# A new order of turns for every engine in the tile part of a vision transformer kernel

## The chip, the cores and the metric

The kernel runs on one core of a Trainium2 chip. The metric is the device time of one execution in microseconds (us), as the median of repeated runs. The engines are named as in the profile: PE is TensorE's matmul stream and PEld its weight loads, DVE is VectorE, ACT is ScalarE, POOL is GpSimd and SP is SyncE, which here issues DMAs only. All times in this document are us unless ns is written.

## The reference, cut to what matters

Thirty-two images of 3x128x128 become 64 patch tokens of width 192 each. They pass a tokenizer block with local attention, get a class token in front (65 tokens), pass an attention that keeps only the 26 largest of 65 scores in each row, and end in a mixture of experts (128 experts, 6 for each token, at most 192 pairs of an expert) with a shared expert beside it.

```python
x = einsum('bchpwq,dcpq->bhwd', xp, patch_w) + patch_b          # patches
x = _layernorm(x, ln_g, ln_b) + _sinusoidal_pe(N, D)            # h0
y = sparse_attn(ff(x)) + x                                      # ff0, attention 0, h1
h = ff(y) + y                                                   # ff1, h2
h = concatenate([cls_tok, h], axis=1)
attn_weights = einsum('bhqd,bhkd->bhqk', q, k) * scale          # q, k, v from _layernorm(h)
kth = top_k(attn_weights, 26)[0][..., -1:]
attn = softmax(where(attn_weights >= kth, attn_weights, min))
h = h + (attn @ v) @ W_proj + b_proj                            # h3
x = _layernorm(h); sig = sigmoid(x @ Wg.T)
topk_idx = top_k(sig + e_bias, 6); topk_w = 2.5 * normalised sig
routed = scatter_add(w * (silu(g) * u) @ W_down)                # each expert over its list
shared = silu(x @ Wsg) * (x @ Wsu) @ Wsd
return h + routed + shared
```

## The kernel before, in words

**Tiling.** The 2048 patch tokens are 16 tiles of 128 tokens (2 images each), and the 32 class tokens make a 17th. A tile passes through stages, which are Python generators, one for each stage, tile and engine:

- `patches`: patch embedding on PE (12 matmuls, L903), bias on DVE (L1518), layer norm on DVE (statistics L1312 and L1315, then the Newton steps L1282 to L1302) and on POOL (L1778 subtracts and scales, L1781 multiplies by the gain); `positions` on POOL adds the position table (L1788) and so makes h0.
- `tokens`: the first feed-forward (L696/L697 up, L703 down), its output on DVE (L1530), transposes (L686/L687), q, k and v (L714/L715), scores (L732, the "s0" of the text), softmax, output and h1 (L1545).
- `second_ff`: the second feed-forward, h2.
- `keys_queries`: layer norm (ending in L1322 on DVE), transposes, q, k, v and scores of the second attention (L1534 takes their maximum on DVE, L1537 subtracts it).
- `top_keys`: on DVE four rounds of MAX8 (L1575) and MATCH_REPLACE8 (L1589) over 13 heads, then one operation over all of them (L1601, called "the mask" below, 128x845); then POOL multiplies the exponentials by it (L1829, L1832, L1834).
- `weigh`: softmax times v, projection, h3; `routers`: third layer norm and the router's logits; `routes`: sigmoid on DVE (L1415 adds one, L1418 takes the reciprocal, L1421 adds the bias), the six experts and their weights.
- `shared`: the shared expert, in five turns on PE, four "up" (L866/L867) and a "down" (L872); tanh on ACT (L1165), products on DVE (L1401, L1404), in nine turns there.
- `class_keys`: once, at the start, key and value of the class token (PE L882 to L891) and small tables that DVE casts (L1496 to L1506).

When all tiles are through, the lists of tokens of each expert are made, and a loop over experts runs from about 732 us to the end. The change leaves that loop alone.

**What sets the order.** Each engine executes its instructions strictly in the order in which they were written. `interleave(engine, ...)` (L290) reads a table of words `ORDER[engine]` (L45 to L286): a word such as `patches3*2` lets the engine's generator of stage `patches`, tile 3, run on to its second next `yield`. So the table decides what stands behind what in each engine's stream, and a turn whose operand is not there holds back all that is written behind it. Semaphores carry the dependences between engines.

**Loads.** SP issues the loads at the start in its own order: the weights of the tokenizer and the attention (L621 and around), between them the patches `b_xp<-in_xp` of each tile (384 KB). The table for SP holds the same words before and after.

Of the kernel before, what the change touches and what calls it, by code (L numbers as in the profile page):

```python
# [51 lines left out]
        keys_queries6 routes4*2 patches8*2 positions8 routes4*3 top_keys6 tokens7 tokens8 top_keys6
        keys_queries7 routes5*3 patches9*2 positions9 routes5 top_keys7 routes5 tokens8 tokens9 top_keys7
        keys_queries8 routes6*2 patches10*2 positions10 routes6*3 top_keys8 tokens9 tokens10 top_keys8
        keys_queries9 routes7*3 patches11*2 positions11 routes7 top_keys9 routes7 tokens10 tokens11 top_keys9
        keys_queries10 routes8*2 patches12*2 positions12 routes8*3 top_keys10 tokens11 tokens12 top_keys10
        keys_queries11 routes9*3 patches13*2 positions13 routes9 top_keys11 routes9 tokens12 tokens13 top_keys11
        keys_queries12 routes10*2 patches14*2 positions14 routes10*3 top_keys12 tokens13 top_keys12 tokens14
        routes11*2 keys_queries13 routes11 patches15*2 positions15 routes11*2 top_keys13 tokens14 top_keys13
        tokens15 routes12*5 patches16*2 keys_queries14 positions16 top_keys14 tokens15 top_keys14 tokens16  # L60
        keys_queries15 tokens16 top_keys15*2 routes13*5 keys_queries16 routes14*5 top_keys16*2 routes15*5
# [3 lines left out]
        patches1*10 class_keys1*15 patches2 class_keys1*2 patches2 class_keys1 patches2 class_keys1 patches2  # L65
        class_keys1 patches2*2 class_keys1 patches2*3 tokens1 patches2 tokens1*4 patches3*10 tokens1*2
        patches4*10 tokens1*3 tokens2*4 second_ff1*4 tokens2 second_ff1 keys_queries1*10 tokens2*4 top_keys1*6
        tokens2 top_keys1*7 second_ff2 top_keys1*3 second_ff2*2 tokens3 second_ff2 top_keys1 tokens3*2 top_keys1
        tokens3 second_ff2 top_keys1 keys_queries2 top_keys1 keys_queries2 tokens3 keys_queries2 top_keys1
        keys_queries2 top_keys1 keys_queries2 top_keys1 keys_queries2 top_keys1 keys_queries2 top_keys1  # L70
        keys_queries2*2 top_keys1 keys_queries2 top_keys1*6 tokens3 top_keys1 tokens3 top_keys1*3 top_keys2*6
        tokens3 top_keys2 tokens3 top_keys2 weigh1 top_keys2 weigh1 top_keys2*2 tokens3 top_keys2*4 weigh1
        top_keys2*3 tokens4 top_keys2*2 tokens4*2 routers1 tokens4 second_ff3 top_keys2 second_ff3*2 routers1
        second_ff3 tokens4 top_keys2 routers1 top_keys2 routers1 top_keys2 routers1 second_ff3 routers1
        keys_queries3 routers1 keys_queries3 top_keys2 keys_queries3 routers1 keys_queries3 routers1
        keys_queries3 routers1 keys_queries3 top_keys2 keys_queries3 top_keys2 keys_queries3 top_keys2
        keys_queries3 top_keys2 keys_queries3 top_keys2*3 tokens4 top_keys2 tokens4 top_keys2*2 routes1
        top_keys2 routes1*2 patches5 routes1 patches5 routes1 patches5 routes1 patches5 routes1 patches5 routes1
        patches5 routes1 patches5 routes1 patches5 tokens4 patches5 tokens4 patches5 top_keys3*10 shared1 weigh2
        top_keys3 weigh2 tokens4 top_keys3*4 shared1 top_keys3 weigh2 top_keys3*3 tokens5 top_keys3 routers2  # L80
        top_keys3 tokens5*2 routers2 tokens5 second_ff4 top_keys3 routers2 second_ff4*2 routers2 second_ff4
        tokens5 top_keys3 routers2 top_keys3 routers2 top_keys3 routers2 top_keys3 second_ff4 routers2
        keys_queries4 routers2 keys_queries4 routers2 keys_queries4 top_keys3 keys_queries4 top_keys3
        keys_queries4 top_keys3 keys_queries4 top_keys3 keys_queries4 top_keys3 keys_queries4 top_keys3
        keys_queries4 top_keys3 keys_queries4 top_keys3*2 shared1 top_keys3 tokens5 routes2 tokens5 routes2
        shared1 routes2*4 patches6 routes2 patches6 routes2 patches6 routes2 patches6 routes2 patches6*6
        tokens5*2 top_keys4*10 shared1 weigh3 top_keys4 weigh3 tokens5 top_keys4*4 shared1 top_keys4 weigh3
        top_keys4*3 tokens6 top_keys4 routers3 top_keys4 tokens6*2 routers3 tokens6 second_ff5 top_keys4
        second_ff5*2 routers3 second_ff5 tokens6 routers3 top_keys4 routers3 top_keys4 routers3 top_keys4
        routers3 top_keys4 second_ff5 routers3 keys_queries5 routers3 keys_queries5 routers3 keys_queries5  # L90
        top_keys4 keys_queries5 top_keys4 keys_queries5 top_keys4 keys_queries5 top_keys4 keys_queries5
        top_keys4 keys_queries5 top_keys4 keys_queries5 top_keys4 keys_queries5 top_keys4*2 shared1 top_keys4
        tokens6 routes3 tokens6 routes3 shared1 routes3*4 patches7 routes3 patches7 routes3 patches7 routes3
        patches7 routes3 patches7*6 tokens6*2 top_keys5*10 shared1 top_keys5*3 weigh4 top_keys5 weigh4 tokens6
        top_keys5*6 shared2 top_keys5 weigh4 top_keys5 routers4 top_keys5 routers4 top_keys5 tokens7 routers4
        top_keys5 routers4 top_keys5 tokens7*2 routers4 tokens7 second_ff6 routers4 top_keys5 second_ff6*2
        routers4 second_ff6 tokens7 routers4 top_keys5 routers4 top_keys5 routers4 second_ff6 top_keys5
        keys_queries6 top_keys5 keys_queries6 top_keys5 keys_queries6 top_keys5 keys_queries6 top_keys5
        keys_queries6 top_keys5 keys_queries6 top_keys5 keys_queries6 shared2 keys_queries6*3 routes4*2 tokens7
        routes4 tokens7 patches8 routes4 patches8 routes4 patches8 routes4 patches8 routes4 patches8 routes4  # L100
# [234 lines left out]
def tower_kernel(nc, a, out):  # L335
# [4 lines left out]
    with ctx:  # L340
# [203 lines left out]
        def S(name):  # L544
            return named[name]
# [1203 lines left out]
        def _(pool):  # L1749
# [22 lines left out]
            def noted(name, s):  # L1772
                return seen[name, s]
# [209 lines left out]
```

## Time and profile before

| | us |
|---|---|
| median of 3 runs | 918.73 (918.19 to 920.47) |
| span of the profiled execution | 934.0 |
| PE busy in it | 829.8 (89%) |
| DVE busy in it | 708.0 (76%) |
| ACT busy in it | 344.4 (37%) |
| POOL busy in it | 282.1 (30%) |

The profile is of one execution, recorded by the chip's profiler; its span is 15.3 us longer than the median of the runs. The page gives no other time of that execution than its span. Names of lines and tiles in it are those of the kernel's source. In a timeline row the first number is the start, counted from the start of the span, and the second the duration; what stands in brackets is the idle time of the engine before the instruction and the one that ended it.

### The profile page before, as it was taken

The page shows a single profiled execution, that of the slowest core. Times are in us where ns is not written, and L with a number is a line of the kernel's source. Part 1 is how long each engine was busy: PE and PEld are TensorE (multiplying, and loading weights), DVE is VectorE, ACT ScalarE, POOL GpSimd, SP SyncE. Part 2 cuts the span into 40 slices and gives each one's busy share as a digit, 9 for nine tenths or more (in the row PEclk, how much of TensorE's full clock was granted, in tenths as well). Part 3 has the DMA queues.
Part 4 walks back from the last instruction along what each step waited for, and adds up shares of the span by engine and source line. Part 5 has one row for each costly group of instructions (what it writes and reads, how often), then busy time and mean ns, then how long its engine had stood idle before and what let it go on. Part 6 is the DMA issues. An engine that isn't in the chain of part 4 may idle for free.

```text
span 934.0 us, 22043 instructions
## 1 busy us (share of the span) xinstructions
PE 829.8 (89%) x7539; PEld 734.0 (79%) x7539; DVE 708.0 (76%) x3681; ACT 344.4 (37%) x971; POOL 282.1 (30%) x354
## 2 busy tenths in 40 slices
PE   3687899899899899899899999998998999999993
PEld 2576688788788888888899989988877777777762
DVE  4446899999899899899998987777665556565562
ACT  0335553544545544544545444422211122222221
POOL 7111212412412303313213131121120355554553
PEclk7889999999999999999999999999987899998997
DMA  8500010101101101101101100010111566565651
GB/s 237 134 18 1 2 40 9 39 19 36 29 17 36 30 17 37 30 11 42 30 11 39 31 19 11 26 36 20 41 36 48 133 172 158 145 146 134 152 123 27
DMA packets 50277, 54.23 MB, mean 58 GB/s; under 512 B 9013, under 2 KB 43579, under 8 KB 50156
## 3 DMA queue, kind: packets, MB, share of 16 engines
q1 hardware_dynamic: 41228, 43.89, 16.5%
q0 software_dynamic: 6352, 7.62, 4.7%
q10 hardware_dynamic: 2608, 1.60, 0.7%
q8 instruction: 47, 0.77, 0.4%
q14 instruction: 42, 0.34, 0.1%
HBM read 42.40 MB, written 10.69 MB: 57 GB/s over the span
## 4 chain that ended last, share of the span: by engine, by line
PE 44%; DVE 39%; issue 5%; ACT 5%; SPq 3%; DVEq 1%; DMA 1%; POOL 1%; POOLq 0%; ACTq 0%
DVE b_arena L1589 10%; PE p_big L1041 5%; PE p_big L1046 4%; SPq L621 3%; DVE b_top_a L1575 3%; PE p_big L732 3%; PE p_big L696 3%; PE p_big L697 3%; DVE b_top_d L1575 2%; PE p_shared L866 2%; PE p_small L703 2%; PE p_shared L867 2%; DVE b_top_b L1575 2%; DVE b_top_c L1575 2%; PE p_shared L872 2%
## 5 line engine op out<-in xcount | busy, mean ns | idle before, releaser
L696 PE MATMUL p_big<-b_xT,b_ff1a 128*128 128x128 f32 x384 | 76.8, 283 | 1.2 <-ACT b_xT L1071 1.2
L697 PE MATMUL p_big<-b_xT,b_ff1b 128*128 128x128 f32 x384 | 75.8, 280 | 0.0
L1864 POOL DMA_INDIRECT b_arena<-x_rows,b_index x44 | 43.5, 988 | 102.0 <-DVE b_index L1657 95.3
L1041 PE MATMUL p_big<-b_xeT,b_arena 128*116 128x192 f32 x320 | 64.5, 346 | 0.6 <-ACT b_xeT L1179 0.6
L1071 ACT COPY b_xT<-p_small 128x256 f32<-128x256 f32 x96 | 35.1, 380 | 79.0 <-PE p_small L687 78.8
L1798 POOL TENSOR_TENSOR b_arena<-b_kY,b_mask_k 64x256 f32<-64x256 f32 x16 | 9.8, 610 | 178.1 <-ACT b_kY L1096 178.1
L732 PE MATMUL p_big<-b_arena,b_q_blk 128*128 128x256 f32 (+3 forms) x256 | 49.3, 335 | 15.8 <-ACT b_q_blk L1103 15.8
L696 PEld LDWEIGHTS p_big<-b_xT,b_ff1a 128*128 128x128 f32 x384 | 61.0, 198 | 2.5 <-ACT b_xT L1071 2.5
L1829 POOL TENSOR_TENSOR b_arena<-b_arena 128x768 f32<-128x768 f32 x16 | 27.0, 1687 | 116.3 <-DVE b_arena L1601 116.3
L1041 PEld LDWEIGHTS p_big<-b_xeT,b_arena 128*116 128x116 f32 x320 | 52.1, 185 | 11.5 <-issue 10.8
L697 PEld LDWEIGHTS p_big<-b_xT,b_ff1b 128*128 128x128 f32 x384 | 60.0, 197 | 0.0
L732 PEld LDWEIGHTS p_big<-b_arena,b_q_blk 128*128 128x128 f32 x256 | 41.0, 190 | 24.1 <-issue 12.6
L903 PE MATMUL p_small<-b_patch_w,b_xp 128*128 128x192 f32 x192 | 37.9, 351 | 17.9 <-DMA b_xp<-in_xp 11.6
L903 PEld LDWEIGHTS p_small<-b_patch_w,b_xp 128*128 128x128 f32 x192 | 34.0, 206 | 19.1 <-DMA b_xp<-in_xp 12.1
L1728 DVE SCALAR_TENSOR_TENSOR b_hid<-b_hid,p_big 116x384 f32<-116x384 f32 x20 | 11.1, 554 | 49.3 <-ACT b_hid L1249 38.4
L1640 DVE TENSOR_TENSOR b_arena<-b_iota_b,b_slot_twice 128x1536 bf16<-128x1536 bf16 (+1 forms) x46 | 46.0, 1003 | 0.8
L1165 ACT ACTIVATE b_th<-p_shared 116x256 f32<-116x256 f32 x46 | 17.7, 385 | 75.2 <-PE p_shared L867 75.2
L1589 DVE MATCH_REPLACE8 b_arena<-b_top_c,b_arena 128x65 f32<-128x65 f32 x208 | 41.6, 209 | 0.0
L1589 DVE MATCH_REPLACE8 b_arena<-b_top_b,b_arena 128x65 f32<-128x65 f32 x208 | 41.3, 211 | 0.2 <-issue 0.2
L1589 DVE MATCH_REPLACE8 b_arena<-b_top_a,b_arena 128x65 f32<-128x65 f32 x208 | 41.1, 211 | 0.3 <-issue 0.3
L866 PE MATMUL p_shared<-b_xT_late,b_wsga 128*116 128x128 f32 x184 | 37.0, 283 | 2.1 <-DVE b_inner L1404 1.8
L1120 ACT ACTIVATE b_arena<-b_arena 128x768 f32<-128x768 f32 (+1 forms) x32 | 28.2, 880 | 25.9 <-DVE b_arena L1537 18.7
(393 smaller groups left out, 2538.0 us busy)
## 6 DMA issues: line engine op xcount, KB each, us to landing
b_arena<-in_w_gate_up SPq DMA_DIRECT2D x20, 464.0 KB
b_arena<-in_w_down SPq DMA_DIRECT2D x20, 336.0 KB
b_xp<-in_xp SPq DMA_DIRECT2D x16, 384.0 KB, 3.1
b_arena<-in_w_gate_up SPq DMA_DIRECT2D x40, 116.0 KB
xT_rows<-b_xmT SPq DMA_DIRECT2D x16, 128.0 KB, 1.9
b_xT_late<-xT_rows SPq DMA_DIRECT2D x16, 128.0 KB, 2.5
h_rows<-b_h SPq DMA_DIRECT2D x16, 96.0 KB, 1.6
x_rows<-b_xm SPq DMA_DIRECT2D x32, 48.0 KB, 2.0
```

Source lines behind the costliest of these rows:

```text
L696: mm(o, ff1a[:, c * 128:(c + 1) * 128], xTa[s][:], start=True, stop=False)
L697: last = mm(o, ff1b[:, c * 128:(c + 1) * 128], xTb[s][:], start=False, stop=True)
L732: last = mm(big[s][:, g, at:(4 + 2 * m) * keys], q_blk[s][:, m, g, :], k[:, g, :, :].rearrange("p j k -> p (j k)"), start=True, stop=True)
L866: mm(o, wa[:, c * SC:(c + 1) * SC], xa, start=True, stop=False)
L903: last = mm(small[2][:, 0:D], xp[:, c, :], patch_w[:, c, :], start=(c == 0), stop=(c == KC - 1))
L1041: mm(big[r][0:SC, bank, j * CAP:(j + 1) * CAP], w_gu[s][:, c:c + SC], xeT[s][:, 0, :], start=(j == 0), stop=False)
L1046: last = mm(big[r][0:SC, bank, j * CAP:(j + 1) * CAP], w_gu_late[s][rows, c:c + SC], xeT[s][rows, 1, :], start=False, stop=(j == 1))
L1071: cp((xT[s] if to is None else to)[:, 0:256].rearrange(both, t=128)[:, :, 0:rows], small[s][:, 0:256].rearrange(both, t=128)[:, :, 0:rows] ...
L1575: last = V.max(top[:, 8 * h:8 * h + 8], src[:, h * NKEY:(h + 1) * NKEY])
L1589: last = V.match_replace(work[:, h * NKEY:(h + 1) * NKEY], top[:, 8 * h:8 * h + 8], src[:, h * NKEY:(h + 1) * NKEY], -3e38)
L1640: tt(hot[s][:, tiles, 0:CAP].rearrange(pairs, two=2), iota_b[:].rearrange("p (c two) -> p c two", two=2).unsqueeze(1).to_broadcast(shape), ...
L1864: G.indirect_dma_start(xg[s][0:rows, h, :], None, x_rows[:, :], bass.IndirectOffsetOnAxis(index[s][0:rows, h:h + 1], 0)).then_inc(S(f"gath ...
```

## The change

The five tables of words change for POOL, DVE, ACT and PE; SP's keeps its order. One line of PE's table at its start, before and after:

```diff
-        patches1 patches2 class_keys1*2 tokens1*6 patches3 tokens1*2 patches4 tokens1*4 tokens2 second_ff1
+        patches1 patches2 tokens1*3 patches3 tokens1*4 class_keys1 patches4 class_keys1 tokens1*5 tokens2
...
```

In POOL's stream the turns of `patches` and `routes` alternate one by one from tile 5 on, and two waits are added in `patches`; `gathers` gets one more `yield`, so that its waiting part is a turn of its own:

```diff
             def patches(v):
                 yield "normal"
+                if v > 1:
+                    pool.wait_ge(pool_step, noted("n0_scaled", 3))
                 pool.wait_ge(S("n0_rstd"), v)
                 gts(norm0[:], patch_x[:], mv[3][:, 0:1], rstd[3][:], op0=ALU.subtract, op1=ALU.mult).then_inc(S("n0_norm"), 1)
                 yield
+                if v > 1:
+                    pool.wait_ge(S("h0_ready"), v - 1)
                 pool.wait_ge(S("n0_norm"), v)
                 gt(patch_n[:], norm0[:], ln_g[:], ALU.mult).then_inc(pool_step, note("n0_scaled", 3))
...
                 last.then_inc(S("hot_cleared"), 1)
+                yield
                 pool.wait_ge(S("x_stored"), 64 * TILES + 64)
```

The kinds and numbers of operations stay as they are. The shared experts' turns shift a little against the tiles: of PE's 85 such turns 21 stood ahead of the 12th tile's `keys_queries` and 24 stand there now, 54 stood ahead of the 16th tile's and 52 do now. Line numbers of the kernel after are 11 higher for all that the text names on PE, DVE and ACT (L903 is L914, L1601 is L1612).

PE at the start, between the first tile's "up" and its queries. Before, "down" (L703), the transposes of its output and then the third tile's patches (L903) stand in this order:

```order
24 L696 MATMUL p_big<-b_xT,b_ff1a 128x128
25 L697 MATMUL p_big<-b_xT,b_ff1b 128x128
26 L703 MATMUL p_small<-b_ff,b_hid 128x192 x6
27 L686 MATMUL p_small<-b_ident,b_norm 128x128
28 L687 MATMUL p_small<-b_ident,b_norm 128x128
29 L903 MATMUL p_small<-b_patch_w,b_xp 128x192 x6
30 L714 MATMUL p_big<-b_xT,b_wqk0a 128x128
```

The same place after (L914 is the patches, L714 is now "down", L725 the queries):

```order
14 L707 MATMUL p_big<-b_xT,b_ff1a 128x128
15 L708 MATMUL p_big<-b_xT,b_ff1b 128x128
16 L914 MATMUL p_small<-b_patch_w,b_xp 128x192 x6
17 L714 MATMUL p_small<-b_ff,b_hid 128x192 x6
18 L697 MATMUL p_small<-b_ident,b_norm 128x128
19 L698 MATMUL p_small<-b_ident,b_norm 128x128
20 L725 MATMUL p_big<-b_xT,b_wqk0a 128x128
```

The third tile's patches moved ahead of the first tile's "down" and its transposes.

PE a little later, after the queries and keys of tile 1 (L893 to L902 are the class token's matmuls, which stood in rows 2 to 11 before, ahead of tile 1's first transpose). After:

```order
29 L733 MATMUL p_small<-b_wv0b,b_xT 64x96 x2
30 L893 MATMUL p_small<-b_ident,b_norm 128x32
31 L894 MATMUL p_small<-b_ident,b_norm 128x32
32 L914 MATMUL p_small<-b_patch_w,b_xp 128x192 x6
33 L898 MATMUL p_small<-b_cxTa,b_wqk1a 128x1
34 L899 MATMUL p_small<-b_cxTb,b_wqk1b 128x1
35 L898 MATMUL p_small<-b_cxTa,b_wqk1a 128x1
```

The class token's matmuls and the fourth tile's patches moved in between tile 1's values and its scores.

DVE around the mask of a middle tile. Before (L1601 the mask, L1296 to L1322 the layer norm of `keys_queries` of the next tile, L1404 a product of the shared expert, L1415 and L1418 of `routes`):

```order
833 L1601 TENSOR_TENSOR b_arena<-b_arena,b_top_d 128x845
834 L1296 SCALAR_TENSOR_TENSOR b_newton<-b_rstd,b_scaled 128x1
835 L1404 TENSOR_TENSOR b_inner<-b_th,p_shared 116x2x128
836 L1299 SCALAR_TENSOR_TENSOR b_newton<-b_newton 128x1
837 L1302 SCALAR_TENSOR_TENSOR b_rstd<-b_newton,b_rstd 128x1
838 L1322 TENSOR_SCALAR b_norm<-b_h,b_mv,b_rstd 128x192
839 L1415 TENSOR_SCALAR b_sig<-b_sig 128x128
```

After, at the corresponding place (L1310 was L1299, L1313 was L1302, L1333 was L1322, L1612 the mask, L1529 the patches' bias, L1426 was L1415):

```order
676 L1310 SCALAR_TENSOR_TENSOR b_newton<-b_newton 128x1
677 L1586 MAX b_top_d<-b_arena 128x8 x3
678 L1313 SCALAR_TENSOR_TENSOR b_rstd<-b_newton,b_rstd 128x1
679 L1586 MAX b_top_d<-b_arena 128x8
680 L1333 TENSOR_SCALAR b_norm<-b_h,b_mv,b_rstd 128x192
681 L1612 TENSOR_TENSOR b_arena<-b_arena,b_top_d 128x845
682 L1529 TENSOR_TENSOR b_patch_x<-p_small,b_patch_b 128x192
683 L1426 TENSOR_SCALAR b_sig<-b_sig 128x128
```

The layer norm moved from behind the mask to before it, and `routes` and the patches of the next tile now follow it.

## Rows read from the trace of the kernel before

**Rows 1.** The page: the span and PE's busy time
```profile
span 934.0 us, 22043 instructions
PE 829.8 (89%) x7539; PEld 734.0 (79%) x7539; DVE 708.0 (76%) x3681; ACT 344.4 (37%) x971; POOL 282.1 (30%) x354
```

**Rows 2.** Stretches: window and length, busy by engine, clock, DMA share, GB/s
```profile
150.00:500.00 350.00, 323.84 (x3007) 299.49 (x3007) 329.51 (x1912) 169.78 (x492) 91.78 (x140) 1.00 0.10 29
276.20:348.50 72.30, 66.53 (x627) 61.31 (x627) 68.41 (x397) 35.38 (x103) 19.66 (x30) 1.00 0.09 27
500.00:700.00 200.00, 190.28 (x1696) 175.32 (x1694) 155.06 (x858) 68.26 (x196) 41.20 (x67) 0.99 0.09 26
```

**Rows 3.** Waits in 150 to 500: total, times, longest
```profile
PE p_big L732 <- ACT b_q_blk L1103: 10.9, 14, 1.1
...
PE p_small L686 <- DVE b_norm L1322: 6.3, 4, 1.6
```

**Rows 4.** Timeline of DVE around two masks
```profile
276.19 1.03 DVE L1601 TENSOR_TENSOR b_arena<-b_arena,b_top_d 128x845 f32<-128x845 f32 x1
278.01 1.03 DVE L1415 TENSOR_SCALAR b_sig<-b_sig 128x128 f32<-128x128 f32 x1
...
304.68 0.15 DVE L1299 SCALAR_TENSOR_TENSOR b_newton<-b_newton 128x1 f32<-128x1 f32 x1
...
309.55 1.04 DVE L1601 TENSOR_TENSOR b_arena<-b_arena,b_top_d 128x845 f32<-128x845 f32 x1
310.97 1.63 DVE L1299 SCALAR_TENSOR_TENSOR b_newton<-b_newton 128x1 f32<-128x1 f32 x1
...
313.34 0.22 DVE L1415 TENSOR_SCALAR b_sig<-b_sig 128x128 f32<-128x128 f32 x1
```

**Rows 5.** Timeline of POOL behind the same two masks
```profile
277.40 1.56 POOL L1829 TENSOR_TENSOR b_arena<-b_arena 128x768 f32<-128x768 f32 x1 [3.99 <-DVE b_arena L1601]
...
310.76 1.82 POOL L1829 TENSOR_TENSOR b_arena<-b_arena 128x768 f32<-128x768 f32 x1 [1.41 <-DVE b_arena L1601]
```

**Rows 6.** Timeline of PE at the transposes behind a mask
```profile
241.25 0.33 PE L686 MATMUL p_small<-b_ident,b_norm 128*128 128x128 f32 x1 [1.57 <-DVE b_norm L1322]
```

**Rows 7.** Chain of waits at the start: start, us, what
```profile
25.80 8.99 SPq L621
...
35.49 5.73 DMA b_xp<-in_xp
...
41.27 2.22 PE p_small L903 x12
```

**Rows 8.** Timeline of PE in the first tile
```profile
20.15 3.76 PE L903 MATMUL p_small<-b_patch_w,b_xp 128*128 128x192 f32 x12 [9.99 <-DMA b_xp<-in_xp]
...
29.29 0.48 PE L686 MATMUL p_small<-b_ident,b_h 128*128 128x128 f32 x1
...
36.49 2.22 PE L703 MATMUL p_small<-b_ff,b_hid 128*128 128x192 f32 x12 [1.63 <-DVE b_hid L1333]
39.27 0.33 PE L686 MATMUL p_small<-b_ident,b_norm 128*128 128x128 f32 x1 [0.56 <-DVE b_norm L1530]
...
46.87 1.55 PE L732 MATMUL p_big<-b_arena,b_q_blk 128*128 128x256 f32 x8 [1.23 <-ACT b_q_blk L1103]
48.25 2.12 PE L903 MATMUL p_small<-b_patch_w,b_xp 128*128 128x192 f32 x12
51.33 0.87 PE L747 MATMUL p_big<-b_ident,b_arena 128*128 128x128 f32 x6 [0.96 <-ACT b_arena L1120]
```

**Rows 9.** Stretches of the start: columns as in rows 2
```profile
19.00:24.00 5.00, 3.85 (x14) 3.62 (x14) 1.55 (x9) 0.00 (x0) 0.00 (x0) 0.57 0.82 199
...
23.84:29.29 5.45, 3.67 (x19) 2.66 (x18) 0.29 (x1) 2.83 (x12) 0.00 (x0) 0.77 0.93 202
41.00:46.00 5.00, 4.37 (x40) 4.06 (x40) 2.05 (x8) 1.58 (x7) 0.64 (x1) 1.00 0.26 82
```

**Rows 10.** Timeline of DVE: the first tile's h1
```profile
57.11 0.36 DVE L1545 TENSOR_TENSOR b_h<-p_small,b_h 128x192 f32<-128x192 f32 x1 [2.89 <-PE p_small L808]
```

More of the change, by code:

```diff
@@ L52 @@
[L52 to L61, printed above, removed]
+        patches1*2 positions1 patches2*2 positions2 patches3 tokens1 patches3 patches4 positions3 tokens1
@@ L70 @@
[L70 to L74, printed above, removed]
@@ new lines @@
+        top_keys7 keys_queries8 top_keys7 keys_queries8 top_keys7 keys_queries8 top_keys7 keys_queries8
+        top_keys7 keys_queries8 top_keys7 keys_queries8 top_keys7 keys_queries8 top_keys7 keys_queries8
+        top_keys7 patches10 routes6 patches10 routes6 tokens9 patches10 tokens9 patches10 routes6 patches10
+        routes6 patches10 routes6 patches10 routes6 patches10 routes6 patches10 routes6 patches10 routes6
+        shared3 routes6 shared3 top_keys8*9 tokens9 top_keys8 tokens9 weigh7 top_keys8 weigh7 top_keys8*2
@@ L192 @@
+        class_tile16*3 shared14 class_tile16 shared14 class_tile16*2 routes16*5 shared14 routes16*5 shared15
+        route16 shared15 route16*2 shared15 route16 shared15 route16*2 ranks16 route16 shared15 route16 shared15
+        route16 shared15*2 ranks16*5 shared16 shared15 shared16 ranks16*2 shared16*2 ranks16*2 shared16*2
+        ranks16 shared16 ranks16 shared16 ranks16 shared16 ranks16 shared16*2 ranks16*2 shared16*2 ranks16*2
+        shared16 ranks16 shared16*2 ranks16*3 shared16*2
     """,
@@ L238 @@
+        shared12*2 weigh15 stores12 shared13*4 weigh16*2 routers15*2 shared14 weigh16 stores13 shared14*3
+        routers16*2 router16 stores14 shared15 router16 shared15*3 shared16 stores15 shared16*7 stores16
         first_rows17 stores17
@@ new lines @@
+        second_ff12 tokens13 second_ff12*2 tokens13*2 second_ff12*2 routers10 tokens13 shared5 routers10
+        tokens13 patches14 keys_queries12 tokens13 keys_queries12 shared5 keys_queries12 tokens13 shared6
+        weigh11*2 tokens13 weigh11 shared6 weigh11 tokens13 weigh11 tokens13 shared6 second_ff13 tokens14
+        second_ff13 tokens14*2 routers11 second_ff13 routers11 tokens14*2 second_ff13*2 tokens14 shared6
+        tokens14 patches15 keys_queries13 tokens14 keys_queries13 shared6 keys_queries13 tokens14 shared7
@@ L286 @@
+        shared13 weigh16 shared14 class_tile16 shared14*2 routers16*2 shared14 class_tile16 shared15
+        class_tile16 shared15*3 ranks16 shared16 shared15 ranks16 shared16*2 ranks16 shared16 ranks16 shared16*2
+        ranks16 shared16*2 ranks16 shared16*2 ranks16
     """,
```

417 lines of the change are left out of this document (211 added, 206 removed).

## The prediction

> **What bounds the kernel now.** I read the page first. PE is busy for 829.8 of 934.0 us [rows 1], so the kernel as a whole is bound by PE, and what an order of turns can win is PE's idle time, 104 us in all. The stretches come next, to see where it lies. In the steady tile part from 150 to 500 PE is busy for 323.8 of 350, idle for 26.2, and DVE is busy for 329.5, idle for 20.5: both are nearly full, and DVE a bit more so. The pattern repeats every two tiles: from the mask at 276.19 to the second mask after it there are 72.3 us, with PE busy for 66.5 and DVE for 68.4 [rows 2, 4]. From 500 to 700 PE is idle for 9.7 [rows 2]. Since both engines have to be passed by each pair of tiles, DVE's 68.4 is a floor of today's instructions: at most 3.9 us a pair, and 350/72.3 = 4.8 pairs in the stretch. Then the waits of that stretch: PE waits 10.9 for the masked queries that ACT writes (L1103) ahead of the scores L732, and 6.3, in four pieces, for the layer norm's result that DVE writes (L1322) [rows 3]. Last the chain of waits, for the start: it runs on SP's queue, which stands still for 8.99 us on a load of weights, goes over the patches' load (35.49, 5.73 long) and ends in the third tile's patch matmuls at 41.27 [rows 7], and from there in tile 1's scores at 46.87 [rows 8].
>
> **Start: tile 1 is queued behind a load.** Before, "down", the transposes of its output and then the third tile's patches stand on PE in this order; "down" ran at 36.49 and the transposes at 39.27, ahead of the wait for the load. In the new order the third tile's patches stand in front of both. SP's queue is unchanged, so the patches arrive at 41.27 as before [rows 7]. What now comes behind them and came before them is:
>
> - "down", 2.22; from its end to the start of the transposes DVE's turn, 39.27 - 36.49 - 2.22 = 0.56; the transposes and ACT's copy, together about 0.9 (from 39.27 the next operation but for the load would have begun near 40.2, by 0.33 + 0.27 + 0.3 of rows like it). Sum 3.7.
> - The class token's matmuls, from tile 1's front to between its values and its scores: they took 5.45 from 23.84 to 29.29, with PE busy for 3.67 at a granted clock of 0.77, the rest a wait for ACT's copy [rows 9]. I take 3.67 x 0.77 = 2.8 at full clock, and the copy's wait of 1.8 is partly covered by the fourth tile's patches, which stand between.
> - The fourth tile's patches, 2.12 [rows 8], less the 1.23 that the scores waited for ACT and that they cover: +0.9.
> - The clock. Behind 9.99 us of idle the first tile's twelve patch matmuls took 3.76, and the stretch had a clock of 0.57, near the lower of the two levels (1.2 of 2.4 GHz); the third tile's took 2.12 to 2.22 in a stretch at 1.00 [rows 7 to 9]. In the new order PE has done tile 1's "up" by about 31 (it begins 5.45 earlier, as the class token's matmuls are gone from ahead) and then idles for some 10 us until 41.27. So the third tile's patches begin slow: +1.5.
>
> Together 3.7 + 2.8 + 0.9 + 1.5 = 8.9: scores at 55.8 instead of 46.87, and h1, which came 57.11 - 46.87 = 10.2 after them [rows 8, 10], at 66. What the change wins at the front (tile 1's "up" 5.45 earlier) ends in the wait. The chain already passed through 41.27, so no slack takes the delay up. Bounds: +7, if the class token's matmuls cost only 1 and half of the clock's loss falls on matmuls that wait anyway; +10.5, if the copy's 1.8 is not covered. Below zero it can't be as long as the load comes at 41.27. I take **+9**.
>
> **Middle: the layer norm ahead of the mask.** Behind a mask, POOL multiplies by it (L1829, 1.56 and 1.82), and a small DVE operation that meets it is stretched: L1299 took 1.63 at 310.97 and ended with L1829 at 312.6, where it took 0.15 at 304.68. At the mask before, 276.19, it was L1415 that took 1.03 instead of 0.22 [rows 4, 5]. Where L1299 is hit, the layer norm is late and PE's transposes wait, 1.57 at 241.25 [rows 6], four such times in the stretch, 6.3 in all [rows 3]. In the new order the layer norm ends before the mask, so these 6.3 go. What is late next is L1415, which stands two places behind the mask in every second tile now: a stretch of about 1.3 (1.63 less 0.15 less what L1529 covers) on DVE, as before in kind, but on `routes`, for which PE doesn't wait at once. The Trainium skill, in "SBUF — State Buffer", section "SBUF: two separate sides", has it that DVE and GpSimd share a port which whoever starts first holds for the whole instruction. By that rule the operation behind the mask is held up wherever it stands and the stretch only changes its victim, which would leave DVE's busy time as it is and take off PE's 6.3 alone; the ends of L1299 and L1829, 0.02 apart, agree.
>
> The wait for L1103 (10.9 in 14 pieces) meets scores that stand directly behind the queries. The new order puts the patches (twelve matmuls, 2.1) between queries and scores of the first attention; the second attention's queries and scores are adjacent in every second tile, and the outputs' transposes and projections of the first are adjacent in all. I count half of the 10.9 as gone, 5.4, and as new (by the wait of 1.23 at 46.87 [rows 8], the dearest of its kind) 1.1 in each of 4.8 pairs, 5.3. Net of waits: 6.3 + 5.4 - 5.3 = 6.4. Before 150 the pattern is the same for two tiles, after 500 for some, with waits that are smaller (9.7 idle in 200 [rows 2]): nothing more for it. Floor: DVE's 68.4 a pair allows 3.9 x 4.8 = 18.7 at most. Bounds: 0, if DVE sets the pace and its busy time doesn't change, to -16 (10.9 + 6.3 less 1, all of both waits). I take **-6**.
>
> **The two waits on POOL.** L1778 and L1781 wait for the tile before to be through with the same buffers. They are satisfied long before in steady state, since the tile before is some 36 us (half of 72.3) ahead, and POOL is busy 19.7 of 72.3 [rows 2]. At the start the tiles come closer, but POOL is followed by `positions` of a tile that PE needs later. Cost 0, bounds 0 and +1, in the start.
>
> **End of the tile part.** PE has two shared turns more left after the last tile's queries: PE-bound at 190.3 of 200 [rows 2], it does them anyway, and in a stretch with idle time they may fill it. I take **-1**, bounds -3 and +3.
>
> **Sum.** 9 - 6 + 0 - 1 = +2. The span of the profiled execution is 934.0 and the median of the runs 918.73; the terms are differences and I add them to both alike: 936.0 as a profile, 918.7 + 2 = **920.7** as the median. Its own range is 917 to 925.
>
> **Rivals.**
>
> - *The steady part wins all of it.* If PE's waits for ACT and DVE (17.2 [rows 3]) nearly all go and the early tiles give a share too, the middle is worth 16: 918.7 + 9 - 16 = 911.7. For it: patches between queries and scores, the layer norm before the mask, POOL's turns alternating so that no operation waits behind a long one. Against it: DVE at 68.4 of 72.3 has itself to lose its idle time, as it has to be at 98% then.
> - *The steady part wins nothing and the start costs* (slower). DVE is what sets the pace between masks, and the stretched L1415 stands in front of the maximum of the scores (L1534) now, so that the 1.3 is paid in each second tile instead of hidden; the new adjacencies eat what L1103 gave. Then 918.7 + 9 - 0 to -2 = 926. It decides where DVE's idle time per pair stays at or above 3.9. For it: DVE is fuller than PE in all of 150 to 500. Against: PE's four waits of 1.6 fall on the pair's path.
> - *The start is absorbed.* If the load of the third tile's patches lands earlier (SP's queue standing still for 8.99 depends on what else moves), PE doesn't wait, and the delay is that of the 3.7 + 2.8 shifted in front of nothing: near 0. With -6 and -1: 911.7 to 912. Against it: SP's order is the same, and its queue stood still on a load of weights, not on PE.
>
> **Chances.** Forecast 0.40; wins all 0.30; wins nothing 0.22; absorbed 0.08. A difference under 0.3% (2.8 us) can't be told from none here. The forecast's own spread of 917 to 925 lies in "same" for more than half (0.22), above it for 0.16 and below for 0.02; the first rival is faster for 0.28 and the same for 0.02, the second slower (0.22), the third faster for 0.06 and the same for 0.02. Faster 0.36, same 0.26, slower 0.38. The range is 910 to 929: it holds the first and the second rival's centres and the sum of the bounds of the start and the middle where they fall on one side (+10.5 and 0).
>
> **What would show it.** In the new profile: PE idle for about 10 us ahead of L914 at 41, released by the patches' load, with a clock below 1 behind it; tile 1's scores at 55 to 56 and its h1 near 66. Between 150 and 500: no wait of PE's transposes for L1333; a pair of masks 71 us apart; PE's idle time near 20 instead of 26.2; L1426 stretched behind each second mask and L1310 nowhere. It is wrong if the mask of the last tile comes earlier than before, as the start's 9 are then won back in the middle, or if the third tile's patches begin before 38.

## The result and the profile after

The kernel after takes 898.5 us in the median (896.17 to 899.03, 4 runs), the kernel before 919.6 in the same series; the ratio is 0.977, with an interval of 0.975 to 0.979. That is 21 us faster, where the prediction said 920.7 and 910 to 929. The time is outside the range, on the side of the first rival.

The page of the kernel after, its span and its busy times, against [rows 1]:

```profile
span 894.3 us, 22073 instructions
PE 810.4 (91%) x7539; PEld 725.9 (81%) x7539; DVE 684.2 (77%) x3681; ACT 345.0 (39%) x971; POOL 280.3 (31%) x354
```

The same 3681 DVE instructions are busy for 24 us less. (In e2, a run below with the old order from tile 2 on, they are busy for 705.8.) The next view shows stretches of the kernel after, with the columns of [rows 2]: from 150 to 500, one pair of masks, and the two stretches from the first mask to the 12th and from there to the 16th.

```profile
150.00:500.00 350.00, 337.89 (x3208) 314.67 (x3205) 325.16 (x1999) 180.75 (x523) 100.74 (x159) 1.00 0.10 29
280.10:348.35 68.25, 65.62 (x627) 61.00 (x626) 63.59 (x396) 35.52 (x103) 19.22 (x30) 1.00 0.10 28
116.80:489.60 372.80, 357.64 (x3408) 332.34 (x3409) 347.17 (x2152) 192.32 (x553) 101.99 (x156) 1.00 0.10 29
489.60:641.20 151.60, 147.99 (x1383) 140.49 (x1382) 129.77 (x776) 63.43 (x183) 33.11 (x51) 1.00 0.09 27
```

A pair of masks is 68.25 us instead of 72.3 [rows 2]. PE does its 627 matmuls in it as before and is idle for 2.6 instead of 5.8; DVE's 396 instructions are busy for 63.6 instead of 68.4. To see the whole tile part I took the start of every mask (L1601 before, L1612 after) from the timelines:

| mark (us) | before | after | difference so far |
|---|---|---|---|
| h1 of tile 1 | 57.1 | 67.2 | +10.1 |
| mask 1 | 106.2 | 116.8 | +10.6 |
| mask 4 | 204.0 | 211.8 | +7.8 |
| mask 8 | 348.4 | 348.4 | 0 |
| mask 12 | 494.0 | 489.6 | -4.4 |
| mask 16 | 656.7 | 641.2 | -15.5 |
| first matmul of the experts | 732.1 | 709.6 | -22.5 |

So the start lost 10, and the rest of the tile part won it back by mask 8 and much more behind it. The profiled execution of the kernel before was itself disturbed near its end: its experts took 186.9 from the start of their first matmul to the end of their last, at a granted clock of 0.96, where every other kernel here took 169.8 (the clock was 1.00 in e2 and in the kernel after), and that is why its span is longer than the median and its last row above isn't quite comparable. The run e2 has 70.9 from mask 16 to the experts, the kernel after 68.4. The sum is then +10.6 up to mask 1, -26.0 from there to mask 16 and -2.5 behind it, -17.9; marks are of one execution each, and runs of one kernel differ by 3 to 9 us, so it stands beside the -21 of the medians.

### The profile page after: what moved, and what is told of

Same layout as the page of the kernel before. It is cut to its first block, busy times and chain, and to the rows that moved or that the text cites. A ratio compares the mean times of both kernels' runs of the same rounds, so it can differ in the third digit from the quotient of the medians.

```text
span 894.3 us, 22073 instructions
## 1 busy us (share of the span) xinstructions
PE 810.4 (91%) x7539; PEld 725.9 (81%) x7539; DVE 684.2 (77%) x3681; ACT 345.0 (39%) x971; POOL 280.3 (31%) x354
## 4 chain that ended last, share of the span: by engine, by line
PE 75%; DVE 12%; ACT 5%; SPq 4%; issue 2%; DMA 1%; ACTq 0%; POOL 0%; DVEq 0%; POOLq 0%
PE p_big L1052 6%; PE p_small L714 5%; PE p_big L743 5%; PE p_big L707 4%; PE p_big L708 4%; PE p_shared L877 4%; PE p_shared L878 4%; PE p_big L1057 4%; SPq L632 4%; DVE b_arena L1600 3%; PE p_small L914 3%; PE p_shared L883 2%; PE p_big L725 2%; PE p_small L976 2%; PE p_big L726 2%
## 5 line engine op out<-in xcount | busy, mean ns | idle before, releaser
L914 PE MATMUL p_small<-b_patch_w,b_xp 128*128 128x192 f32 x192 | 41.0, 371 | 27.5 <-DMA b_xp<-in_xp 20.0
L1052 PE MATMUL p_big<-b_xeT,b_arena 128*116 128x192 f32 x320 | 62.3, 338 | 0.6 <-ACT b_xeT L1190 0.6
L914 PEld LDWEIGHTS p_small<-b_patch_w,b_xp 128*128 128x128 f32 x192 | 36.0, 216 | 29.6 <-DMA b_xp<-in_xp 20.8
L1052 PEld LDWEIGHTS p_big<-b_xeT,b_arena 128*116 128x116 f32 x320 | 50.1, 179 | 10.7 <-issue 10.0
L1844 POOL TENSOR_TENSOR b_arena<-b_arena 128x768 f32<-128x768 f32 x16 | 27.3, 1705 | 80.3 <-DVE b_arena L1612 80.3
L1651 DVE TENSOR_TENSOR b_arena<-b_iota_b,b_slot_twice 128x1536 bf16<-128x1536 bf16 (+1 forms) x46 | 46.1, 1004 | 0.8
L1586 DVE MAX8 b_top_a<-b_arena 128x8 f32<-128x65 f32 x208 | 28.3, 212 | 17.1 <-ACT b_arena L1125 17.1
L1739 DVE SCALAR_TENSOR_TENSOR b_hid<-b_hid,p_big 116x384 f32<-116x384 f32 x20 | 11.1, 554 | 34.5 <-ACT b_hid L1260 34.5
```

The costliest lines, as they stand in the source:

```text
L914: last = mm(small[2][:, 0:D], xp[:, c, :], patch_w[:, c, :], start=(c == 0), stop=(c == KC - 1))
L1052: mm(big[r][0:SC, bank, j * CAP:(j + 1) * CAP], w_gu[s][:, c:c + SC], xeT[s][:, 0, :], start=(j == 0), stop=False)
L1651: tt(hot[s][:, tiles, 0:CAP].rearrange(pairs, two=2), iota_b[:].rearrange("p (c two) -> p c two", two=2).unsqueeze(1).to_broadcast(shape), ...
```

## The experiments

The tables of turns of different engines can't be mixed freely, since a turn of one engine that is behind another's waits for ever. So each experiment moves turns from one of the two orders, and is compared by its median and by the times of its marks. The runs e2, e3 and e6, which have the old order in the middle, also hold the two new waits on POOL and the new `yield` of `gathers`. The medians of before in the four series were 919.1, 918.8, 917.7 and 919.7.

**e1 and e2: the start alone.** All engines have one order up to the second feed-forward of tile 1 and the other behind it. On PE, e1 against the kernel after:

```diff
-        patches1 patches2 tokens1*3 patches3 tokens1*4 class_keys1 patches4 class_keys1 tokens1*5 tokens2
+        patches1 patches2 class_keys1*2 tokens1*6 patches3 tokens1*2 patches4 tokens1*4 tokens2
         second_ff1 ...
```

> The kernel after, but with the old order of all engines up to the second feed-forward of tile 1 (tile 1's down and transposes ahead of the third tile's patches, class token's matmuls in front). Theory (the new start costs what the traces show, h1 of tile 1 at 67.2 instead of 57.1, and the rest of the tile part runs on at its own pace): about 10 us faster than the kernel after, 888 to 890. Rival (the later start is made up for in the first tiles, since engines then have less to do or idle less): within 3 us of the kernel after, 896 to 900.

Measured: 886.9 (886.7 to 889.4), ratio to before 0.965 (0.963 to 0.967).

> The kernel before, but with the new order of all engines up to the second feed-forward of tile 1. Theory: 10 us slower than the kernel before, 928 to 930. Rival (absorbed later): within 3 us of the kernel before, 916 to 922.

Measured: 930.7 (926.3 to 932.0), ratio 1.0125 (1.011 to 1.014). Both are on the theory's side, 1 us beyond its bounds, with 11.6 us each way: the start's cost is real, additive and nowhere absorbed. (By the marks e1 is 9.4 ahead of the kernel after at mask 1 and 9.6 at mask 16; of the 11.6 between the medians 2 lie within the spread of the runs.) PE in the kernel after:

```profile
31.43 0.63 PE L708 MATMUL p_big<-b_xT,b_ff1b 128*128 128x128 f32 x2
42.30 3.93 PE L914 MATMUL p_small<-b_patch_w,b_xp 128*128 128x192 f32 x12 [10.24 <-DMA b_xp<-in_xp]
46.07 2.11 PE L714 MATMUL p_small<-b_ff,b_hid 128*128 128x192 f32 x12
48.74 0.33 PE L697 MATMUL p_small<-b_ident,b_norm 128*128 128x128 f32 x1 [0.56 <-DVE b_norm L1541]
...
52.29 2.22 PE L914 MATMUL p_small<-b_patch_w,b_xp 128*128 128x192 f32 x12
...
56.44 1.57 PE L743 MATMUL p_big<-b_arena,b_q_blk 128*128 128x256 f32 x8
```

"Down" (L714) could have run at once; it stands behind patches that waited 10.24 for their load and then took 3.93 instead of 2.22 (granted clock 0.53 from 42.3 to 46.1, and 1.00 from 52.3 on), and tile 1's scores start at 56.4 instead of 46.9 [rows 8].

**e3: the norm ahead of the mask, in the kernel before.** On DVE:

```diff
-        ... top_keys5 keys_queries6 top_keys5(mask) keys_queries6 shared2 keys_queries6*3 routes4 ...
+        ... top_keys5 keys_queries6*5 top_keys5(mask) shared2 routes4 ...
```

> The kernel before, with one thing of the new order: on DVE the last four steps of the layer norm of keys and queries stand ahead of the mask in the four tile pairs (masks 5, 7, 9, 11) in which they stood behind it. Theory A (PE's four waits of 1.6 for that norm and L1299's stretch of 1.5 lie on the path): 4 x 1.5 to 4 x 3 = 6 to 12 us faster than before, 907 to 913. Rival B (L1415 and its neighbours, now right behind the mask, take the stretch over, and DVE sets the pace): within 3 us of before.

Measured: 916.5 (913.4 to 921.0, 10 runs), ratio 0.9975 (0.9954 to 0.9996): 2.6 us faster, inside the bound of Rival B. Gaps between masks that were 38.9 became 37.4, but those that were 33.4 became 34.4. DVE and POOL behind a mask of e3 (L1593 is the mask, L1407 the addition to the sigmoid, L1825 POOL's product):

```profile
312.58 0.38 DVE L1314 TENSOR_SCALAR b_norm<-b_h,b_mv,b_rstd 128x192 f32<-128x192 f32 x1
312.88 1.03 DVE L1593 TENSOR_TENSOR b_arena<-b_arena,b_top_d 128x845 f32<-128x845 f32 x1
313.83 0.41 DVE L1396 TENSOR_TENSOR b_inner<-b_th,p_shared 116x256 f32<-116x256 f32 x1
314.16 1.83 DVE L1407 TENSOR_SCALAR b_sig<-b_sig 128x128 f32<-128x128 f32 x1
...
314.08 1.82 POOL L1825 TENSOR_TENSOR b_arena<-b_arena 128x768 f32<-128x768 f32 x1 [2.39 <-DVE b_arena L1593]
```

Taking the norm away only moved the stretch to L1407, 1.83 instead of 0.22, ending with POOL's product.

**e4: the norm behind the mask, in the kernel after.** The reverse move, in 12 tiles.

```diff
-        ... keys_queries6 top_keys5 keys_queries6 top_keys5(mask) patches8 routes4 ...
+        ... top_keys5(mask) keys_queries6*3 patches8 routes4 ...
```

> The kernel after, with the last three steps of the layer norm of keys and queries behind the mask in every tile from the second mask to the 13th, as they stood before in every second. Theory A (what meets GpSimd's product behind the mask decides: the Newton steps are stretched by it, reciprocal, reduce and statistics are not): 12 tiles x (1.5 of stretch, and up to 1.5 of wait of PE) = 18 to 36 us slower than the kernel after, 916 to 934. Rival B (PE's own order, patches between queries and scores, gave the gain): under 6 us slower, 898 to 904.

Measured: 932.2 (930.4 to 933.1), 34 us above the kernel after and 13 above the kernel before: the number of Theory A, at its upper end. From mask 1 to mask 16 it is 556.4 instead of 524.5. In e4 (L1325 is the norm's last step, L1836 POOL's product; the last row is of the waits of PE from 118 to 518):

```profile
332.68 1.80 DVE L1325 TENSOR_SCALAR b_norm<-b_h,b_mv,b_rstd 128x192 f32<-128x192 f32 x1
...
332.55 1.81 POOL L1836 TENSOR_TENSOR b_arena<-b_arena 128x768 f32<-128x768 f32 x1 [2.17 <-DVE b_arena L1604]
...
PE p_small L689 <- DVE b_norm L1325: 18.3, 9, 3.5
```

The 34 us aren't the price of the stretch alone. L1325 is stretched at 11 of the 12 masks (1.52 to 1.80 instead of 0.38), 14.4 in all. The rest comes with the norm being later at all, which would cost something without any stretch: PE, whose order is fitted to an early norm, waits, and behind the wait of 2.55 that ended at 188.5 its clock was 0.50 from 190 to 193. So the run doesn't separate the neighbour from the place, and Rival B, that PE's own order gave the gain, isn't refuted by it.

**e5: two neighbours exchanged, in the kernel after.** `patches8 routes4 patches8 routes4` becomes `patches8*2 routes4*2` behind a mask, `routes3 shared1` becomes `shared1 routes3`.

> The kernel after, with two neighbouring turns of DVE exchanged behind each mask from the second to the eighth, so that adding one to the sigmoid (L1426) comes one operation later and meets GpSimd's product by the mask; nothing else moves, and PE waits for neither of the two. Theory A (what meets the product decides, and DVE sets the pace): 7 masks x 1.2 to 1.5 us = 8 to 11 us slower than the kernel after, 907 to 910. Rival B (DVE's time there lies in its slack, only the norm on PE's path counted in the run with the late norm): under 3 us, 897 to 901.

Measured: 900.6 (899.6 to 902.9), 2.1 above the kernel after, by its bounds Rival B. The traces say why. First the kernel after (L1844 is POOL's product), then e5:

```profile
314.84 1.03 DVE L1612 TENSOR_TENSOR b_arena<-b_arena,b_top_d 128x845 f32<-128x845 f32 x1
315.79 0.35 DVE L1529 TENSOR_TENSOR b_patch_x<-p_small,b_patch_b 128x192 f32<-128x192 f32 x1
316.06 0.21 DVE L1426 TENSOR_SCALAR b_sig<-b_sig 128x128 f32<-128x128 f32 x1
316.19 0.35 DVE L1323 BATCH_NORM_STATS2 b_stat<-b_patch_x 128x6 f32<-128x192 f32 x1
316.46 0.93 DVE L1429 RECIPROCAL b_sig<-b_sig 128x128 f32<-128x128 f32 x1
317.31 0.89 DVE L1545 TENSOR_REDUCE b_mx<-p_big 128x12 f32<-128x768 f32 x1
...
316.04 1.91 POOL L1844 TENSOR_TENSOR b_arena<-b_arena 128x768 f32<-128x768 f32 x1 [2.46 <-DVE b_arena L1612]
```

```profile
318.18 0.36 DVE L1321 BATCH_NORM_STATS2 b_stat<-b_patch_x 128x6 f32<-128x192 f32 x1
318.46 1.50 DVE L1424 TENSOR_SCALAR b_sig<-b_sig 128x128 f32<-128x128 f32 x1
319.99 0.95 DVE L1427 RECIPROCAL b_sig<-b_sig 128x128 f32<-128x128 f32 x1
...
283.50 0.21 DVE L1424 TENSOR_SCALAR b_sig<-b_sig 128x128 f32<-128x128 f32 x1
```

At four of the seven masks the addition took 0.21 as before: at masks 4 and 6 it began 0.02 behind the product's start (283.50, the product at 283.48), at mask 8 0.28 ahead of it, and at mask 3 it stood ahead of the mask itself. At masks 2, 5 and 7, where it began 0.3 to 0.4 behind the product's start, it took 1.29, 1.50 and 1.50. The gap to the next mask grew by 0.8 and 1.1 behind masks 5 and 7 (33.5 to 34.3 and 34.6) and not behind mask 2, so a stretch of 1.3 in the steady part costs 0.8 to 1.1. The run fits neither theory whole: the bound of Rival B holds because only three masks were changed, and at these the price is nearer to Theory A.

**e6: both moves, in the kernel before.** The norm ahead of the mask as in e3, and the addition to the sigmoid right behind it at masks 3 to 11:

```diff
-        ... top_keys6(mask) tokens8 routes5 tokens8 routes5 shared2 routes5 ...
+        ... top_keys6(mask) routes5 tokens8*2 routes5 shared2 routes5 ...
```

> The kernel before, with the layer norm of keys and queries ahead of the mask (as in the run with the early norm) and the addition to the sigmoid right behind the mask at masks 3 to 11, so that a reduce from PSUM, a product with PSUM or the reciprocal meets GpSimd's product. Theory A: the stretch is gone at nine masks, 5 x 0.8 + 4 x 1.5, and with it the wait of PE, up to 4 x 1.5: 10 to 16 us faster than before, 903 to 909. Rival B (the order behind the mask is worth little without the rest of the new order): 914 to 919, like the early norm alone.

Measured: 905.7 (904.4 to 907.0), ratio 0.987 (0.982 to 0.992), 13 us faster than before: Theory A. One pair of masks of e2, whose middle is that of the kernel before, and one of e6:

```profile
287.90:360.10 72.20, 66.44 (x626) 61.23 (x625) 68.31 (x397) 35.32 (x103) 19.64 (x30) 1.00 0.09 27
```

```profile
272.00:341.80 69.80, 66.27 (x626) 61.24 (x626) 66.07 (x397) 35.39 (x103) 19.82 (x30) 1.00 0.09 28
```

DVE is busy for 2.2 less with the same instructions, and the pair is 2.4 shorter. Of the 4.0 that a pair of the kernel after is shorter, these two moves of DVE make 2.4. All of it lies between masks 3 and 12; behind them, where e6 changes nothing, it takes 162.9 to mask 16, as e2 does with 162.8.

**e7: PE's patches later, in the kernel after.** `patches7 keys_queries5 tokens6 keys_queries5` becomes `keys_queries5 tokens6 keys_queries5 patches7`.

> The kernel after, with PE's patch matmuls of tiles 5 to 16 behind the second turn of keys and queries, nearer to where they stood before, so that they no longer stand between queries and scores of the first attention. Theory A (DVE's order gave the gain): up to 4 us slower than the kernel after, 897 to 903. Rival B (PE's waits for the masked queries were the path): 12 tiles x 0.7 to 1.1 = 8 to 13 us slower, 906 to 912.

Measured: 969.0 (966.9 to 969.5), 70 us slower than the kernel after, outside both. In the waits of e7 from 150 to 480 this stands:

```profile
DVE b_patch_x L1528 <- PE p_small L913: 46.8, 9, 6.1
```

DVE's table has the patches' bias right behind the mask, and all its work behind it waits for the moved matmuls, 5 us a tile. This says that the tables have to fit each other, and nothing about how much the patches' place on PE is worth by itself. That stays open.

**e8: POOL's product cut, in the kernel before.**

```diff
-                gt(a_pairs[...], weights[:, :, 0:6, 0:NP], kept[:, :, 0:6, 0:NP], ALU.mult)
+                g, j = (2, 6) if v == 1 else (1, 1)
+                gt(a_pairs[...][:, 0:g, 0:j, :], weights[:, 0:g, 0:j, 0:NP], kept[:, 0:g, 0:j, 0:NP], ALU.mult)
```

> The kernel before, with GpSimd's first product by the mask cut from 768 to 64 columns from the second tile on (the other columns keep the first tile's values, so the output is another and the lists of experts too; the time up to the last mask is what counts). Theory A: no long product behind the mask, so the stretch on DVE (12.8 us in the tile part) goes and PE's four waits with it: the stretch of time from the first mask to the last falls from 550.5 by 12 to 19. Rival B (the stretches lie in slack): it falls by less than 4.

Measured: from mask 1 to mask 16 536.6 us (105.0 to 641.5) instead of 550.5, 13.9 less: Theory A; the median is 902.9. The cut also lets POOL end 1.2 to 1.5 us earlier at each mask, which may have a share in it. With no long product behind the mask the step that took 1.63 takes what it needs:

```profile
303.22 0.15 DVE L1299 SCALAR_TENSOR_TENSOR b_newton<-b_newton 128x1 f32<-128x1 f32 x1
```

How large the stretches are in all can be estimated from the timelines of DVE between mask 1 and mask 16. I add up what single operations took above the median of their kind (all runs together), where that is over 0.3:

| kernel | stretches, us | mask 1 to mask 16, us |
|---|---|---|
| before | 17.2 | 550.5 |
| e3 | 19.0 | 548.9 |
| e6 | 8.3 | 539.8 |
| e8 | 4.4 | 536.6 |
| after | 6.2 | 524.5 |

In e6 and e8 the time falls with the stretches (10.7 for 8.9, 13.9 for 12.8). In the kernel after it falls by 26.0 for 11.0.

**e9, e10 and e12: a better start for the new order.** e1 is already 12 us faster than the kernel after. The third and fourth tiles' patches aren't needed by tile 1's chain, so I put more of what waits for loads behind tile 1.

```diff
 e9, PE:   patches1 patches2 class_keys1*2 tokens1*8 patches3 patches4 tokens1*4
 e10, PE:  patches1 patches2 tokens1*8 class_keys1 patches3 patches4 class_keys1 tokens1*4   (ACT: tokens1*8 class_keys1*3 tokens1*4)
 e12, PE:  patches1 patches2 tokens1*8 patches3 tokens1*4 patches4 class_keys1*2             (ACT: tokens1*12 class_keys1*3)
```

> The kernel of the run with the old start (886.9), with the third tile's patches behind tile 1's scores on PE, and on DVE behind the maximum and the subtraction. PE waited 1.56 for the load at 41.27 and did 2.2 of patches ahead of the queries. Theory (tile 1's chain sets when everything starts): h1 of tile 1 3 us earlier, total 883 to 885. Rival (the later patches delay tile 3 or 4 and it comes back): 886 to 888.

> The new order, with a start of its own: tile 1's up at once as in the kernel after, but down, queries and scores ahead of everything that waits for the third tile's load, class token and patches 3 and 4 behind the scores. Theory: tile 1's scores near 41 and its h1 near 51 to 52 instead of 67.2 (kernel after) and 56.4 (old start): 881 to 883. Rival (weights or tables loaded behind become the wait, or the first tiles make it even): 885 to 890.

Measured: 894.1 (891.3 to 894.4) and 893.8 (892.0 to 897.7), outside theory and rival in both, 7 us slower than e1, though the scores of e10 did begin at 40.9. First e9, then e10:

```profile
53.87 3.68 PE L909 MATMUL p_small<-b_patch_w,b_xp 128*128 128x192 f32 x12 [3.23 <-DMA b_xp<-in_xp]
```

```profile
40.88 1.55 PE L738 MATMUL p_big<-b_arena,b_q_blk 128*128 128x256 f32 x8 [1.24 <-ACT b_q_blk L1109]
47.87 3.74 PE L909 MATMUL p_small<-b_patch_w,b_xp 128*128 128x192 f32 x12 [3.06 <-DMA b_xp<-in_xp]
...
53.02 0.16 ACT L1199 COPY b_qcls<-p_small 128x2 f32<-128x2 f32 x1 [10.06 <-PE p_small L894]
...
54.97 0.86 ACT L1126 ACTIVATE b_arena<-b_arena 128x768 f32<-128x768 f32 x1
```

Two new waits of the kind that the change itself had made. The fourth tile's patches wait 3.1 to 3.2 for their load, in front of the rest of tile 1, and then take 3.7 instead of 2.2; and on ACT, in e10, a copy for the class token waits 10.06 for matmuls that PE does behind those patches, with tile 1's exponentials (L1126) queued behind the copy.

> The new order with a start in which tile 1 runs through before anything that waits: on PE its down, queries and scores, then patches 3 (their load had landed at 41 to 42), the rest of tile 1, and only then patches 4 and the class token's matmuls; on ACT the class token's copies behind all of tile 1's turns, as they held its exponentials for 10.06 in the run before. Theory: scores near 41, h1 near 51 to 52, first mask near 102 instead of 107.3 (old start), total 881 to 883. Rival (what now comes behind h1, class token's copies on DVE and patches 4, delays tile 2 and the first mask as much): 885 to 888, first mask at 106 or later.

Measured: 885.0 (883.7 to 886.1), ratio 0.963 (0.961 to 0.965). The marks are those of the theory, the total is at the edge of the rival. h1 of tile 1 came at 49.8 instead of 56.4 in e1, the first mask at 102.6 instead of 107.3; but the interval of the ratio overlaps with that of e1 (0.963 to 0.967), so that 2 us between the two aren't shown. Both beat the kernel after, by 11.6 and 13.5 us.

**e11: a filler in PE's remaining wait.** In tiles 4, 6 and 8 `keys_queries4*2 tokens5` and the shared turn behind it became `keys_queries4 shared1 keys_queries4 tokens5`, in the kernel of e10.

> The kernel of the run before this one, with a shared expert's turn of PE moved between queries and scores of the second attention in tiles 4, 6 and 8, where PE waits 1.33 for the masked queries. Theory (PE's idle time is the path now): 3 x 1.3 = 4 us less than that run. Rival (the wait moves to the product that the moved turn covered): within 1.5 us of it.

Measured: 914.5 (910.8 to 918.4, 10 runs), 21 us slower than e10, outside both. In e11:

```profile
185.29 0.77 PE L872 MATMUL p_shared<-b_xT_late,b_wsga 128*116 128x128 f32 x2 [3.57 <-DVE b_inner L1410]
```

```profile
185.29:191.53 6.24, 6.24 (x32) 5.72 (x33) 0.00 (x0) 0.00 (x0) 2.33 (x6) 0.57 0.00 0
```

The wait of 1.3 was traded for one of 3.6, since the shared turn needs a product that DVE's table has later; and behind it PE ran at a clock of 0.57, so that the scores took 2.37 instead of 1.56, with the turn itself now in front of them. The gaps of those three tiles grew from 33.0 to 33.5 up to 39.6 to 40.4.

## Why the prediction was wrong

**The start** was right in place and near in size: the wait for the load came (10.24, forecast about 10), the scores at 56.4 (forecast 55.8), h1 at 67.2 (forecast 66), the slow patches cost 1.7 (forecast 1.5), and the whole is +10.1 at h1 against the term of +9. By the medians e1 and e2 price it at 11.6, a little above its bound of +10.5. The rival that it would be absorbed is refuted.

**The middle is the step that failed.** It was -6, with bounds of 0 and -16. Measured from mask 1 to mask 16 it is 524.5 instead of 550.5, -26.0; a pair of masks is 68.25 where 71 was forecast, and PE is idle for 12.1 of 150 to 500 where 20 was. The mask of the last tile comes earlier than before (641.2 against 656.7), which the prediction itself had named as the sign of being wrong. Four of its parts were wrong:

- "the stretch only changes its victim, which would leave DVE's busy time as it is". The trace of before had the counterexample, a reduce that ran on beside the product of 277.40 [rows 5] and took what it takes anywhere:

```profile
277.14 0.95 DVE L1534 TENSOR_REDUCE b_mx<-p_big 128x12 f32<-128x768 f32 x1
```

  This one began 0.26 ahead of the product, and neither was longer for the other. A reciprocal inside the product (532.55, 1.82 long) kept its time too:

```profile
532.78 0.94 DVE L1418 RECIPROCAL b_sig<-b_sig 128x128 f32<-128x128 f32 x1
```

  What meets the product decides. The new order begins the addition to the sigmoid before the product starts, or within 0.02 of it, and puts statistics, reciprocal, reduce and reads from PSUM next to it; e3 shows the victim changing, e6 and e8 show it gone (13 and 14 us). The Trainium skill, "SBUF — State Buffer", section "Who interferes with whom", states it so: a DVE instruction with at most one SBUF input outside the 2-port modes doesn't contend with GpSimd, a tensor_scalar can, a tensor_reduce on this chip never does. The traces agree: the tensor_scalar L1426 took 1.27 at mask 10 instead of 0.21, and the reduces that overlapped the product kept 0.89 to 0.95. I had used half of the rule, that the port is a lock, and left out which instructions ask for it.
- PE's waits. Of the 17.2 for ACT and DVE [rows 3] I let 10.7 stand: half of the 10.9 for the masked queries, and 5.3 of new ones. In the kernel after this is left from 150 to 500:

```profile
PE p_big L743 <- ACT b_q_blk L1114: 4.5, 4, 1.3
```

  None of the four is at scores of the first attention, so all of those waits are gone and not half. At the second attention there is 0.53 at 151 and 1.33 at 184, 252 and 321, and none later, where I had 1.1 in every pair. With the norm's 6.3 gone as forecast, 12.7 of the 17.2 are gone where I had 6.4.
- The floor. I took DVE's 68.4 a pair as fixed by the instructions. In the kernel after the same 396 instructions are busy for 63.6, and PE with 65.6 of 68.25 is now nearer to the bound. A busy time that holds time spent blocked is no floor.
- L1426 in every second mask, forecast as a new stretch of 1.3, took 0.21. I placed it by its rank behind the mask. It starts at 316.06 and the product at 316.04, as good as together, and it isn't stretched; one rank later, in e5, it is. A rank can't tell this, only the starts in a timeline can. (One such step, at mask 10, was stretched in the kernel after, 1.27.) Where it began 0.02 behind the product, at masks 2, 5 and 7, the product took 1.65, 1.91 and 1.91 instead of 1.55 and 1.82, so there it looks as if the product had waited. The start alone doesn't settle it either: at mask 15 a Newton step that also began 0.02 behind was stretched, where it takes 0.21 elsewhere.

```profile
607.85 1.83 POOL L1844 TENSOR_TENSOR b_arena<-b_arena 128x768 f32<-128x768 f32 x1 [23.00 <-DVE b_arena L1612]
607.87 1.82 DVE L1307 SCALAR_TENSOR_TENSOR b_newton<-b_rstd,b_scaled 128x1 f32<-128x1 f32 x1
```

What was right in it: PE's wait for the norm is gone from the steady part.

**The end of the tile part** was -1 and is larger: from mask 12 to mask 16 151.6 instead of 162.7. (These 11.1 are part of the 26.0.) But the kernel after has done 60 matmuls more before mask 12 (3408 against 3348 in e2 for the same stretch, in 15.2 us less) and does 55 fewer in the last one (1383 against 1438), where PE is idle for 3.6 of 151.6 (e2: 5.8 of 162.8). My reading is that the shared turns taken earlier fill time in which PE used to be idle; no run has these turns moved alone. I had read the two more turns left at the end and given no worth to the three more taken by mask 12.

**The two waits on POOL** were put at 0, and that holds: e2 has them with the old order from tile 2 on, and takes 550.8 from mask 1 to mask 16 where the kernel before, without them, takes 550.5.

**The chances.** The first rival, "the steady part wins all of it", had 0.30 and the sign; at 911.7 it was still 13 us short, as its -16 went no further than PE's two waits.

**What stays open.** The two DVE moves of e6 give 10.8 of the 15.0 up to mask 12 (376.9 from mask 1 to mask 12 instead of 387.8; the kernel after 372.9), and don't bear on the 11.1 behind it. That the other 15 of the 26.0 belong to the other moves together (patches between queries and scores on PE, the finer interleaving on DVE and POOL, the earlier shared turns) is only what is left over, and e7, meant to take PE's part out, changed too much. SP's table is among these moves too: it isn't quite the same, as `fetches6`, `fetches7` and `fetches8` stand a few words earlier and `routers15` later. In that rest, the same 5301 matmuls from mask 1 to the experts are busy on PE for 567.1 us in the kernel after and for 577.0 in e2; ends of matmuls are modelled, and I can't say how much of these 9.8 is real.

## What to carry to other kernels

When DVE operations behind a handover to GpSimd are longer than elsewhere, look at which kind meets GpSimd's operation: put a reduce, a reciprocal, statistics or a read from PSUM there, and the short SBUF steps ahead. A busy time can only be used as a floor after what is stretched in it has been taken off. At a start that waits for loads, nothing of the first tile's chain should stand behind a later tile's load on any engine, unless that load has landed by then, as in e12. And in hand-written orders a turn can be moved on one engine alone where no other engine's order hangs on it (e6 won 13 us so); e7 and e11 moved one kind of turn of PE alone, with DVE's order left as it was, and lost 70 and 21 us.

## What the hardware showed

- Beside a GpSimd product of 1.55 to 1.91 us on SBUF (128x768, f32): TENSOR_SCALAR 128x128 took 1.03 to 1.83 instead of 0.21, TENSOR_SCALAR 128x192 took 1.52 to 1.80 instead of 0.38, SCALAR_TENSOR_TENSOR 128x1 took 1.63 instead of 0.15, all ending within about 0.15 of the product's end where the rows above show both. A TENSOR_TENSOR 128x128 with both inputs in SBUF (L1421, mask 12 of the kernel before) took 0.97 instead of 0.28. TENSOR_SCALARs that began 0.02 behind the product kept their 0.21, and the product was 0.1 longer there. RECIPROCAL 128x128 (0.93), TENSOR_REDUCE from PSUM (0.89 to 0.95), BATCH_NORM_STATS2 (0.35) and TENSOR_TENSOR with one PSUM input (0.34 to 0.41) kept their durations.
- After 10.24 us of idle PE, twelve matmuls of 128x192 took 3.93 at a granted clock of 0.53; ten us later the same twelve took 2.22 at 1.00. After shorter waits too the clock was low: 0.57 behind one of 3.57 (e11), 0.50 behind one of 2.55 (e4).
- The pace that an order gives is reproducible: all 15 gaps between masks agree within 0.6 us in e1, e9, e10, e12 and the kernel after, which differ in the start alone.
